# Layer of linear attention and eight experts: normalising, gating and routing moved from a prologue into the attention's steps

### Which function is being tuned?

```python
xn = layernorm(x)                                  # over 128 features, no gain
# attention branch, per batch, 16 heads of 8 features
a = layernorm(xn, g1, be1)
q, k, v = split(a @ qkv_w + qkv_b)
qf, kf = elu(q) + 1, elu(k) + 1
kv = einsum('bhnd,bhne->bhde', kf, v);  z = kf.sum(tokens)
y = (qf @ kv) / max(qf @ z, 1e-6)
x1 = xn + y @ out_w + out_b
attn = x1 + gelu(layernorm(x1, g2, be2) @ w1 + b1) @ w2 + b2      # 128 -> 512 -> 128
# expert branch: eight experts, the best two for each token
gate = xn @ gate_w
weights, sel = top_k(gate, 2);  weights = softmax(weights)
h = swiglu(dense_1_w[e] @ xn + dense_1_b[e])       # 128 -> 512 -> 256, clipped at 9
moe = sum over the token's two e of weights * (dense_2_w[e] @ h + dense_2_b[e])
out = x + attn + moe
```

### Which lines change?

Only batches 0 to 3 have their statistics taken in the prologue, and only 0 to 2 are gated there; the remaining batches are normalised, gated and routed inside the steps, 5, 4 and 3 batches ahead of the feed-forward. Slots are given batch by batch from a running count of each expert (`base`), and GpSimd scatters both choices of a batch behind each other. The plain normalised rows are written by GpSimd for batches 0 to 3 and by ScalarE for the others; before, VectorE wrote them all. The pads are written by SyncE, one run of 256 rows for each expert, at the end of its count. Four tiles' weights are loaded ahead of the rows of the first tile. The diff, cut to its core:

```diff
+        POW = 4
+        ROUTE_LAG, GATE_LAG, NORM_LAG = 3, 4, 5
...
+            sp.wait_ge(s("pads_ready"), 1)
+            ends = nc.values_load_multi_w_load_instructions(
+                pad_at[0:1, :], engines=[SP_E], min_val=0, max_val=NE * CAP,
+                skip_runtime_bounds_check_because="an expert's region holds MT rows more than all tokens")[1]
+            for e in range(NE):
+                sp.dma_start(xs[bass.ds(ends[e], MT), :].rearrange("(p t) w -> p (t w)", t=2),
+                             pad_rows[:, :, :].rearrange("p t w -> p (t w)")).then_inc(s("pad_dma"), 16)
             sp.wait_ge(s("brow_dma"), 48)
-            sp.wait_ge(s("trash_dma"), 32)
+            sp.wait_ge(s("c_ring"), 1)
             sp.wait_ge(s("tile_x_ready"), 2)
-            sp.wait_ge(s("aT_split"), NG)
-            sp.wait_ge(s("c_ring"), 1)
-            sp.wait_ge(s("qf_ready"), NG)
 
             def load_weights(n, e):
...
                 if n == 0:
+                    sp.wait_ge(s("pad_dma"), 16 * (NE + 1))
                     for q in range(4):
-                        sp.wait_ge(list_dma[q], list_count(q, LISTS))
+                        sp.wait_ge(list_dma[q], list_count(q, 2 * NT))
+                    sp.wait_ge(s("qf_ready"), NG)
...
-            jv = places(0, AHEAD)
-            for n in range(AHEAD):
-                load_rows(n, jv[n])
             for lo in range(0, NM, CH):
                 hi = min(lo + CH, NM)
                 ev = experts(lo, hi)
-                if lo + AHEAD < NM:
+                if lo == 0:
+                    for n in range(RW):
+                        load_weights(n, ev[n])
+                    jv = places(0, AHEAD + CH)
+                    for n in range(RW + AHEAD):
+                        load_rows(n, jv[n])
+                    jv = jv[AHEAD:]
+                elif lo + AHEAD < NM:
                     jv = places(lo + AHEAD, min(hi + AHEAD, NM))
-                for n in range(lo, hi):
+                for n in range(max(lo, RW), hi):
...
+            def rows_norm(b, par):
+                pool.wait_ge(s("nb_ready"), b + 1)
+                for t in range(TPB):
+                    c = b * TPB + t
+                    last = g.tensor_scalar(xn_rows[:, c, 0:D], x_all[:, c, :], rr[:, par, 0, t:t + 1],
+                                           nbias[:, par, 0, t:t + 1], ALU.mult, ALU.add)
+                last.then_inc(s("xn_pool"), 1)
+
+            roots(0, 0)
+            roots(1, 1)
+            rows_norm(0, 0)
+            roots(2, 0)
+            rows_norm(1, 1)
+            roots(3, 1)
+            rows_norm(2, 0)
+            rows_norm(3, 1)
...
-            pool.wait_ge(s("inv_done"), NBATCH)
-            for k in range(2):
-                pool.wait_ge(s("slots_ready"), k + 1)
-                pool.wait_ge(s("weights_ready"), k + 1)
-                if k == 1:
-                    for q in range(4):
-                        pool.wait_ge(list_dma[q], list_count(q, NT))
-                    g.iota(ids, pattern=[[SEQ, NBATCH], [1, TPB]], base=TOKENS, channel_multiplier=TPB)\
-                        .then_inc(s("second_rows"), 1)
-                    g.tensor_copy(xn_rows[:, :, D + 1], top[:, 8, :]).then_inc(s("second_rows"), 1)
-                    pool.wait_ge(s("second_rows"), 2)
-                for c in range(NT):
-                    scatter_rows(k * NT + c, xn_rows[:, c, :], slot_u[:, k, c:c + 1])
-            pool.wait_ge(s("pads_ready"), 1)
-            for i in range(2 * NE):
-                scatter_rows(2 * NT + i, pad_row[:, :], pad_idx[:, i // 2, i % 2:i % 2 + 1])
-
-            pool.wait_ge(s("o_done"), 2 * MID + 2)
-            g.memset(br_ring[:, :, :], 0.0).then_inc(s("c_ring"), 1)
+                first_rows(b)
+                for h in range(2):
+                    second_rows(b, h)
...
+            def totals_copy(b):
+                act.wait_ge(s("rank_done"), b + 1)
+                free_wait(act, s("slots_ready"), b)
+                N = 2 * TPB * NE
+                bank, at = rank_place(b)
+                a.activation(rank_s[:, :, :, :].rearrange("p k c e -> p (k c e)"), banks[:, bank, at:at + N], ACT.Copy)
+                a.activation(totals[:, 1:1 + N].rearrange("p (e c) -> p e c", e=NE),
+                             banks[:, bank, at + N:at + 2 * N].rearrange("p (c e) -> p e c", e=NE), ACT.Copy)\
                     .then_inc(s("totals_ready"), 1)
-            best_copy(0)
-            totals_copy(0)
-            best_copy(1)
-            act.wait_ge(s("gdiff_ready"), 1)
-            a.activation(top[:, 4, :], top[:, 3, :], ACT.Exp).then_inc(s("gexp_ready"), 1)
...
-            def act_step(b, ff, att, proj):
+            def act_step(b, ff, att, proj, gated, routed):
                 if ff:
-                    gelus(b, 0)
+                    gelus(b, 0, range(2))
+                if gated:
+                    norm_a(b + GATE_LAG, 0)
+                if ff:
+                    gelus(b, 0, range(2, NF))
+                if gated:
+                    norm_a(b + GATE_LAG, 1)
                 if proj:
                     for h in range(2):
                         high_a(b + 2, h)
+                if gated and b + GATE_LAG >= POW:
+                    rows_norm(b + GATE_LAG)
                 if att:
                     for h in range(2):
                         evac_y(b + 1, h)
                 if ff:
-                    gelus(b, 1)
+                    gelus(b, 1, range(NF))
+                if gated:
+                    for h in range(2):
+                        evac_a(b + GATE_LAG, h, 2 * h)
+                if routed:
+                    totals_copy(b + ROUTE_LAG)
                 if proj:
                     a.activation(warm[:, 0:1], cols[:, 0:1], ACT.Exp)
+                if routed:
+                    gate_exp(b + ROUTE_LAG)
+                if proj:
                     elu_q(b + 2, 0)
...
+            def set_norm(b, mean, roots, var):
+                par = b % 2
+                v.scalar_tensor_tensor(nbias[:, par], mean.rearrange("p (a t) -> p a t", a=1)
+                                       .broadcast_to([P, 2, TPB]), -1.0, roots,
+                                       ALU.mult, ALU.mult).then_inc(s("nb_ready"), 1)
+                v.tensor_tensor(inv1[:, :], var, roots[:, 1, :], ALU.mult).then_inc(s("inv1"), 1)
+                dve.wait_ge(s("inv1"), b + 1)
+                v.tensor_tensor(inv_r2[:, b * TPB:(b + 1) * TPB], inv1[:, :], roots[:, 0, :], ALU.mult)\
+                    .then_inc(s("inv_done"), 1)
...
+            def best_two(b):
+                cs = slice(b * TPB, (b + 1) * TPB)
+                if b == 0:
+                    dve.wait_ge(s("c_j"), 8)
+                dve.wait_ge(s("gates_ready"), b + 1)
+                free_wait(dve, s("rank_done"), b)
+                src = gates[:, cs, :]
+                for k in range(2):
+                    link(v.tensor_reduce(top[:, k, cs], src, AX_X, ALU.max))
+                    link(v.tensor_tensor(pick[:, 0], src, wide(top[:, k, cs]), ALU.is_equal))
+                    link(v.tensor_tensor(pick[:, 1], pick[:, 0], rev_b, ALU.mult))
+                    link(v.tensor_reduce(top[:, 2, cs], pick[:, 1], AX_X, ALU.max))
+                    ins = v.tensor_tensor(oneh[:, k], pick[:, 1], wide(top[:, 2, cs]), ALU.is_equal)
+                    if k == 0:
+                        link(ins)
+                        link(v.scalar_tensor_tensor(pick[:, 2], oneh[:, 0], -BIG, gates[:, cs, :], ALU.mult, ALU.add))
+                        src = pick[:, 2]
+                    else:
+                        ins.then_inc(s("best_ready"), 1)
+                link(v.tensor_tensor(top[:, 5, cs], top[:, 1, cs], top[:, 0, cs], ALU.subtract))
+                v.tensor_tensor(top[:, 3, cs], top[:, 5, cs], inv_r2[:, cs], ALU.mult).then_inc(s("gdiff_ready"), 1)
+
+            def slots(b):
+                cs = slice(b * TPB, (b + 1) * TPB)
+                by_e = [places_t[:, i].rearrange("p (e c) -> p e c", e=NE) for i in range(3)]
+                by_c = [places_t[:, i].rearrange("p (c e) -> p c e", e=NE) for i in range(3)]
+                dve.wait_ge(s("totals_ready"), b + 1)
+                link(v.tensor_tensor_scan(places_t[:, 0], totals[:, 0:2 * TPB * NE], zeros[:, :], 0.0,
+                                          ALU.add, ALU.add))
+                link(v.tensor_copy(st[:, 0:NE], by_e[0][:, :, 0]))
+                link(v.tensor_tensor(adj[:, :], base[:, b % 2, :], st[:, 0:NE], ALU.subtract))
+                v.tensor_tensor(base[:, 1 - b % 2, :], adj[:, :], st[:, 1:NE + 1], ALU.add)
+                link(v.tensor_tensor(by_e[1], by_e[0], adj[:, :].rearrange("p (e a) -> p e a", a=1)
+                                     .broadcast_to([P, NE, 2 * TPB]), ALU.add))
+                link(v.tensor_tensor(by_c[2], rank_s[:, :, :, :].rearrange("p k c e -> p (k c) e"),
+                                     by_e[1].rearrange("p e c -> p c e"), ALU.add))
```

(167 more changed lines are left out.)

298 lines of the change are left out of this document (131 added, 167 removed).

### What does the profiler show before the change?

One profiled execution on the slowest core, in us unless ns is written; L12 is line 12 of the kernel. 1 busy time (PEld: TensorE's weight loads), 2 busy tenths in 40 slices (PEclk: granted clock), 3 DMA queues, 4 the chain that ended last, 5 costly groups with the idle time before them and its releaser, 6 DMA issues. The chain is left out here.

```text
span 545.2 us, 11710 instructions
## 1 busy us (share of the span) xinstructions
PE 473.0 (87%) x3564; PEld 433.6 (80%) x3581; DVE 408.1 (75%) x1044; ACT 326.9 (60%) x734; POOL 339.2 (62%) x330
## 2 busy tenths in 40 slices
PE   2667646899999999999579999999999999999684
PEld 2566545788888888888479999999999999998664
DVE  6996899778585858575757777777777878773993
ACT  1888433538383838383557776777677777764240
POOL 8453037777767777777317686778777776773000
PEclk9988788899999999999869999999999999999997
DMA  7400001111111111111266867777786777733972
GB/s 254 125 2 0 1 20 53 53 57 52 55 46 56 51 55 51 51 57 51 55 189 196 244 198 229 226 216 226 203 237 203 234 228 219 227 111 114 404 311 99
DMA packets 46695, 74.42 MB, mean 137 GB/s; under 512 B 9341, under 2 KB 28809, under 8 KB 46634
## 3 DMA queue, kind: packets, MB, share of 16 engines
q1 hardware_dynamic: 37482, 55.53, 33.7%
q0 software_dynamic: 9152, 18.15, 9.6%
HBM read 51.17 MB, written 23.39 MB: 137 GB/s over the span
## 5 line engine op out<-in xcount | busy, mean ns | idle before, releaser
L377 POOL DMA_INDIRECT expert_rows<-xn_rows,slot_u x128 | 127.4, 995 | 66.1 <-issue 37.8
L977 DVE TENSOR_TENSOR w_split<-ew_ring,w_split 128x512 fp32r<-128x512 f32 x71 | 49.2, 693 | 46.0 <-ACT w_split L554 45.6
L1261 PE MATMUL banks<-w_ring,hs 128*128 128x128 f32 x568 | 82.9, 282 | 0.5 <-DVE hs L990 0.5
L405 POOL DMA_INDIRECT expert_out<-bb,eq x48 | 57.2, 1191 | 35.7 <-ACT bb L571 19.4
L1261 PEld LDWEIGHTS banks<-w_ring,hs 128*128 128x128 f32 x568 | 75.4, 193 | 1.5 <-DVE hs L990 0.7
L1237 PE MATMUL banks<-xT_p,w_split 128*128 128x256 f32 x426 | 69.3, 299 | 6.0 <-DVE xT_p L971 6.0
L1247 PE MATMUL banks<-xT_p,w_split 128*128 128x256 f32 x426 | 71.9, 298 | 0.0
L405 POOL DMA_INDIRECT expert_out<-bb,ek x48 | 56.3, 1174 | 14.6 <-issue 12.5
L1154 PEld LDWEIGHTS banks<-w_s,hh 128*128 128x128 f32 x512 | 62.0, 198 | 0.7
L405 POOL DMA_INDIRECT expert_out<-bb,x x46 | 52.0, 1130 | 16.6 <-issue 12.7
L1237 PEld LDWEIGHTS banks<-xT_p,w_split 128*128 128x128 f32 x426 | 56.2, 194 | 7.6 <-DVE w_split L977 6.8
(11 more groups left out here) (212 smaller groups left out, 954.9 us busy)
## 6 DMA issues: line engine op xcount, KB each, us to landing
ew_ring<-in_ew SPq DMA_DIRECT2D x71, 256.0 KB
w_ring<-in_ew2g SPq DMA_DIRECT2D x71, 129.0 KB
x_all<-in_src SPq DMA_DIRECT2D x8, 512.0 KB, 4.3
aT_all<-expert_out SPq DMA_DIRECT2D x8, 512.0 KB, 9.9
xn_rows<-expert_out SPq DMA_DIRECT2D x8, 512.0 KB, 10.5
out<-x_all SPq DMA_DIRECT2D x7, 512.0 KB, 4.2
eq<-expert_rows SPq DMA_DIRECT2D x24, 132.0 KB, 3.0
ek<-expert_rows SPq DMA_DIRECT2D x24, 132.0 KB
```

What stands on the lines that cost most here:

```text
L377: g.indirect_dma_start(xs, bass.IndirectOffsetOnAxis(ap=index, axis=0), src, None)\
L405: g.indirect_dma_start(ye, bass.IndirectOffsetOnAxis(ap=xg[n % RX][:, t, D:D + 1].bitcast(U32), axis=0), yo[:, n % RY, t, :], None, bounds ...
L977: v.tensor_tensor(w1_split[:, n % RS, 1, :], ew_ring[:, n % RW, :], w1_split[:, n % RS, 0, :], ALU.subtract).then_inc(s("w1_low"), 1)
L1261: mm(banks[:, 6 + n % 2, t * D:(t + 1) * D], hs[:, n % 2, c * MT + t * P:c * MT + (t + 1) * P], w2_ring[:, u, c * D:(c + 1) * D], start=(c ...
```

### What were the times without the change?

| | before |
|---|---|
| median of three runs | 545.86 us |
| the profiled execution's own time | 546.89 us |
| its span | 545.2 us |
| TensorE matmul busy | 473.0 us (87%) |
| VectorE busy | 408.1 us (75%) |
| ScalarE busy | 326.9 us (60%) |
| GpSimd busy | 339.2 us (62%) |
| mean granted TensorE clock | 0.955 of full speed |

### Faster or slower?

New time over old: 1.0615, so slower.

The changed kernel takes 577.84 us (median of four runs, 576.53 to 580.94) against 545.8 us before: a ratio of 1.0615, with a 95% interval of 1.058 to 1.065. It is 32 us slower.

The account below looks back on a forecast made before the run. The prediction took the kernel as a prologue without overlap, then steps bound by TensorE up to the experts. Sum: 545.9 - 32 (prologue) - 6 (early weights) + 18 (six steps) + 2 (opening step) = 528 us, range 513 to 542.

Parts of the forecast that it names:

- 32 us off the prologue: Prologue: five of eight batches' normalising and gating leave, 28 to 30 us, and routing in small pieces saves about 3 more.
- 3 us a step, six steps, 18 us, and 2 in the opening one: Steps: 16 small matmuls and a rank, about 2.5 us of TensorE, plus waits, lengthen six steps and the opening one.
- VectorE reaches 29 us of a step of 29.4, so waits will come with the 2.5: Steps: some 8 us added to VectorE's 21 nearly fill a step, so waits join TensorE's 2.5 us; 3 us a step taken.
- The 8 us to be added: Steps: VectorE's moved work, eight statistics and about 25 short links, some 8 us.
- The scatters fit into a step, so they set nothing: GpSimd in the steps: one batch's 16 scatters, 20 to 23 us with index work, fit into a step and set nothing.
- The early weights take 6 of the 10 us before the experts: Gap before the experts: loading weights early removes 6 of the 10 us.
- The strongest way to the other side: the inserted work stands in order ahead of what TensorE needs, each step grows by 7 us or more, 552 us: Steps: ScalarE's and VectorE's inserted work precedes gelus, evictions and kv masks; 7 us or more a step, 552 us; slower 0.06.

### Why was the prediction wrong?

The forecast was 528 us, and the kernel took 577.84: 32 us slower than the 545.8 before, where 18 us faster was expected.

The main cause is the order of VectorE's work in the attention's steps. The moved routing and statistics stand ahead of the kv mask (three short instructions that make the operand of the attention's matmuls), and the copy of the gates out of their banks stands behind the whole second norm, while TensorE's next projection needs those banks. TensorE waits for the mask (12.3 us in the four full steps with gating) and for the gates (9.0 us there and 6.0 in the opening step). In a step of 39.3 us it was granted half of its clock behind both gaps. With the mask put at the start of VectorE's step, the slots and statistics behind it, and the gates' copy ahead of the norm's eight last instructions, and all work kept, the kernel took 554.86 us: 23.0 of the 32.0 us came back. Alone, the mask's move gave 9.1 us and the gates' copy 15.8.

The 9.0 us that are left are a balance. Against the kernel before, the profile of this better order has a prologue 24.6 us shorter, an opening step 6.7 longer, four full steps with gating 17.8 longer, the next step 4.2, and the stretch up to the first expert matmul 4.1. Of the 17.8, added work is the larger part: the same matmuls added to the kernel before made its four steps 10.5 us longer, and that kernel 8.7 us slower in all. In the last of these stretches the mask's move itself costs 6.0 us (40.1 us against 34.1 in the changed kernel), because it also puts off the last batch's slots: TensorE waits 11.0 us for the first tile's rows there and 3.8 in the changed kernel. With those slots in time the two moves would have given back some 6 us more; this is an estimate from the two stretches, and no run shows it.

- "32 us off the prologue": 24.0 came. The first kv accumulation, with which the attention starts, was at 49.3 us and not at 73.3. The rest was held by TensorE standing idle for 10.8 us there, until VectorE had given batch 0 its slots and chosen the experts of batch 1 in links that hang on one another. With batch 0's attention moved ahead of that, on top of the two moves above, the first accumulation came another 6.7 us earlier, at 42.0 us, which is 31.3 off the prologue; but the time fell by only 4.0 us, since the same links hold the opening step.
- "3 us a step, six steps, 18 us, and 2 in the opening one": this is the step that failed. The full steps grew by 13.0, 11.9, 11.8, 8.7 and 4.1 us, the last one, with the gap before the experts, shrank by 2.0, and the opening one grew by 7.2. The 3 us were taken as the moved TensorE work of 2.5 us and a little more; that term was right (3.1 us by the busy times, and 2.6 when only the matmuls were added to before). What the sum put at next to nothing is the waits (5.6 us in a step of 39.3) and the lower clock behind them (3.1): each instruction of VectorE's list stands behind all those ahead of it.
- "VectorE reaches 29 us of a step of 29.4, so waits will come with the 2.5": the sign was right, the measure wrong. The 29.4 us were a stretch with 204 matmul records; from one kv accumulation to the next, a step of before took 27.4 us with 188, and VectorE was busy for 19.2 of it. The 8 us to be added were about right (7.5 came). In the changed kernel VectorE was busy for 26.8 us of a step of 39.3, and it made TensorE wait for 5.8. The same 26.7 us of VectorE work in another order gave a step of 32.2. A sum of busy times against a step's length could not show this.
- The Trainium skill, "PSUM — Partial Sum Buffer", section "Engine vs sequencer instructions", says that the queues of VectorE, ScalarE and GpSimd are strictly first in, first out. The trace agrees: the 0.7 us of the kv mask, ready to go at about 128.2 us, started at 132.3, behind the slots of one batch and the statistics of another that TensorE didn't need yet.
- The clock was not in the forecast at all. In a step of the changed kernel it was 0.50 of full, the lower of its two levels (1.2 and 2.4 GHz), in the stretches that followed 3.4 and 2.4 us without a matmul. The same instructions took 32.7 us of busy TensorE there and 29.6 with the gaps shortened, so the low clock was 3.1 of the 11.9 us by which that step grew. The Trainium skill, "TensorE: Matmul & The Clock Gate", section "What's actually happening", describes two clock states that depend on how busy TensorE has lately been; by that the waits cost more than their own length, and the trace agrees.
- "The scatters fit into a step, so they set nothing" held for the middle steps, where most of the 118.5 us lie that GpSimd was idle between them. It failed for the last batch: nothing runs behind its scatters but the experts. In the changed kernel they end with the steps (300.4 us against 300.8), so there was no room left, and in each kernel with the mask moved ahead they end 7.2 us behind them and TensorE waits 11.0 to 11.2 us for the first rows.
- "The early weights take 6 of the 10 us before the experts": the gap from the last transposes of the steps to the first expert matmul went from 10.3 to 6.1 us (275.51 - 265.17, 306.30 - 300.16), so 4.2 came. That gap also holds the landing of the last batch's scatters, and no run takes the early weights away alone.
- "The strongest way to the other side: the inserted work stands in order ahead of what TensorE needs, each step grows by 7 us or more, 552 us": this was the mechanism, as far as VectorE goes. ScalarE's part in it did not show: TensorE waited for the gelus for 0.9 us over the four steps, as before. Its size was too small, and its chance of 0.06 far too small, although the diff shows both places: `slots` and `later_stats` ahead of `mask_kv`, and `take_gates` behind `second_norm` with the projection waiting for it.

What stays open: 5.5 us lie between the best kernel of these runs (550.81 us) and the kernel before (545.26 beside it). The late slots of the last batch, waits of up to 1.3 us for the gates in three steps and of 0.8 for a gelu in each of four, and the routing links of the opening step were seen and not taken away.

### What carries over to other kernels?

When work is moved into a stage that one engine bounds, busy times give only the least that it costs. Walk through the order of the helper engine and ask, for each instruction that the bounding engine waits for, what now stands ahead of it; a result that must be copied out of a bank which the bounding engine writes next is such an instruction too. Put what the bounding engine needs first, and the work of later batches where the helper would be idle anyway; but look at the last batch by itself, since work that is put off has no later step to hide in there (here it cost about 6 us). Waits are to be priced with the clock: two gaps of 3.4 and 2.4 us in a step came with 3.1 us more of busy TensorE.

### What did the runs show of the hardware?

- With the gates' copy alone moved ahead of the norm's eight last instructions (562.07 us), three steps with the same 216 matmul records and nearly the same idle time took 36.7, 35.4 and 33.9 us, at a clock of 0.91, 0.95 and 1.00. Gaps of 3.5, 3.4 and 3.4 us ahead of the attention's 16 matmuls were followed by 4.2, 3.7 and 2.2 us for them; in the 2 us behind the gap the clock was 0.50, 0.50 and 1.00. A gap of that length is sometimes paid for at half the clock, sometimes not.
- Eight transposes and eight gate matmuls more in each step of the kernel before left the clock at 1.00 and cost 2.6 us in a full step, and 0.4 in the opening step, where TensorE has gaps.
- VectorE's short adds and multiplies cost nearly the same from 8 to 64 columns: 0.17 us on 8, 0.18 on 24, 0.22 on 64, while 512 columns take 0.69. Not each link is so cheap: a reciprocal of 64 columns took 0.55 us and a scan of 128 took 0.41. The Trainium skill, "VectorE: DVE Perf Modes", section "The TRN2 errata — SBUF-src ops pay a fixed extra latency per instruction", says that many small tiles pay a fixed cost each; the trace agrees. Widening the Newton rounds from 8 to 24 columns was nearly free, while routing in eight pieces pays its 26 links (13 to choose, 9 for the slots, 4 for the weights) eight times.
